# Attention loop: the next batch's projection placed between the scores and the values' product, and ScalarE's exponentials ahead of its copy of that product

**Profiler page.** One profiled execution on the slowest core, in us unless ns is written; L12 is line 12 of the kernel. 1 busy time (PEld: TensorE's weight loads), 2 busy tenths in 40 slices (PEclk: granted clock), 3 DMA queues, 4 the chain that ended last, 5 costly groups with the idle time before them and its releaser, 6 DMA issues.

```text
span 1327.9 us, 27598 instructions
## 1 busy us (share of the span) xinstructions
PE 1151.5 (87%) x6624; PEld 767.5 (58%) x6625; DVE 806.0 (61%) x2725; ACT 476.9 (36%) x1701; POOL 693.3 (52%) x615
## 2 busy tenths in 40 slices
PE   4998799699939976999999999999988379999992
PEld 2444465466614445777777777777765235555551
DVE  5988545244458985568877788788874223333332
ACT  3000212133301001656655556665555023333331
POOL 5774224155554723556666666666664315445441
PEclk9999789799979988999999999999997689999996
DMA  8347023566684403212222222222224335555557
GB/s 277 109 122 255 22 79 106 118 100 101 100 270 140 133 6 95 71 48 61 60 60 70 67 60 60 66 63 64 68 70 141 90 66 86 87 90 88 86 90 214
DMA packets 115847, 131.39 MB, mean 99 GB/s; under 512 B 14176, under 2 KB 101344, under 8 KB 115552
## 3 DMA queue, kind: packets, MB, share of 16 engines
q1 hardware_dynamic: 93152, 100.60, 26.3%
q0 software_dynamic: 21216, 28.93, 13.4%
q10 hardware_dynamic: 1440, 1.40, 0.6%
HBM read 65.75 MB, written 48.34 MB: 86 GB/s over the span
## 4 chain that ended last, share of the span: by engine, by line
PE 70%; issue 8%; DVE 7%; ACT 5%; DMA 5%; SPq 2%; POOL 2%; DVEq 0%; POOLq 0%; ACTq 0%
PE PS L1100 15%; PE PS L967 8%; PE PS L1221 8%; PE PS L1136 7%; PE PS L1170 7%; PE PS L966 4%; PE PS L1210 4%; ACT SCR L852 3%; PE PS L1182 2%; PE PS L1067 2%; PE PS L1164 2%; PE PS L1092 2%; PE PS L1109 2%; PE PS L1055 2%; DMA SCR<-stream 1%
## 5 line engine op out<-in xcount | busy, mean ns | idle before, releaser
L684 POOL DMA_INDIRECT stream<-SCR,row_tokens x114 | 177.1, 1553 | 211.4 <-ACT SCR L839 199.0
L1100 PE MATMUL PS<-WREG,SCR 128*128 x472 | 210.1, 568 | 7.9 <-ACT SCR L816 3.3
L852 ACT ACTIVATE SCR<-SCR 128x128 f32<-128x128 f32 x512 | 198.1, 389 | 16.6 <-DVE SCR L1642 16.5
L721 POOL TENSOR_TENSOR SCR<-SCR 128x512 f32<-128x512 f32 x128 | 133.8, 1065 | 87.4 <-DVE SCR L1655 86.6
L1170 PEld LDWEIGHTS PS<-SCR,WREG 128*128 128x128 f32 x1280 | 154.2, 196 | 37.8 <-issue 30.9
L1170 PE MATMUL PS<-SCR,WREG 128*128 128x128 f32 x1280 | 163.9, 283 | 4.3 <-DVE SCR L1632 3.3
L667 POOL DMA_INDIRECT rows_by_expert<-SCR,POS x96 | 95.3, 993 | 122.3 <-DVE POS L1462 89.1
L1585 DVE COPY SCR<-PS 128x256 f32<-128x256 f32 (+1 forms) x116 | 49.1, 423 | 174.5 <-PE PS L1109 174.5
L1100 PEld LDWEIGHTS PS<-WREG,SCR 128*128 128x128 f32 x472 | 82.0, 193 | 81.7 <-issue 65.3
L1221 PE MATMUL PS<-WOR,SCR 128*128 128x256 f32 x512 | 118.3, 385 | 0.0
L1136 PE MATMUL PS<-WREG,SCR 128*128 (+1 forms) x456 | 117.7, 380 | 0.0
(11 more groups left out here) (181 smaller groups left out, 1987.0 us busy)
## 6 DMA issues: line engine op xcount, KB each, us to landing
SCR<-SCR SPq DMA_DIRECT2D x320, 64.0 KB, 2.0
SCR<-rows_by_expert SPq DMA_DIRECT2D x120, 136.5 KB, 2.1
WREG<-in_w SPq DMA_DIRECT2D x32, 256.0 KB, 3.1
WREG<-in_gu SPq DMA_DIRECT2D x16, 352.0 KB
stream<-zrow SPq DMA_DIRECT2D x2, 2176.0 KB, 12.4
WOR<-toeplitz SPq DMA_DIRECT2D x32, 128.0 KB, 2.1
X<-stream SPq DMA_DIRECT2D x8, 512.0 KB, 7.3
SCR<-stream SPq DMA_DIRECT2D x8, 512.0 KB, 8.1
```

The lines of the kernel that those rows point to most:

```text
L684: g.indirect_dma_start(out=acc[n][u][:, :], out_offset=bass.IndirectOffsetOnAxis(ap=ids[u][:], axis=0), in_=yt[u], in_offset=None, compute ...
L721: g.tensor_tensor(s, s, rinv[i % 2][:, par, :].unsqueeze(2).to_broadcast([P, 4, P]), ALU.mult)\
L852: ins = a.activation(s, s, ACT.Exp, bias=nbias[i % 2][:, par, q:q + 1], scale=-1.0, accum_out=rs[i % 2][:, par, q:q + 1])
L1100: ins = mm(PS[:, 2 + u, 0:2 * inter], xTt[u][:, k, :], up[:, k, ds(e, 1), :].rearrange("p e j -> p (e j)"), start=(k == 0), stop=(k == 1))
```

**Old kernel.**

| what | before |
|---|---|
| median of 3 runs | 1330.65 us |
| profiled execution, its own time | 1329.53 us |
| profiled execution, span of the trace | 1327.9 us |
| TensorE matmul, busy in the span | 1151.5 us (87%) |
| VectorE | 806.0 us (61%) |
| GpSimd | 693.3 us (52%) |
| ScalarE | 476.9 us (36%) |
| share of TensorE in the chain that ended last | 70% |

**Task.**

```python
h = _rms(x, ln_w)
q = (h @ wq).reshape(B, S, NHEADS, HEAD_DIM)
k = (h @ wk).reshape(B, S, KVHEADS, HEAD_DIM)
v = (h @ wv).reshape(B, S, KVHEADS, HEAD_DIM)
q, k = _rope(q, k)
...
scores = jnp.einsum('bqhd,bkhd->bhqk', q, k) / np.float32(np.sqrt(HEAD_DIM))
scores = jnp.where(causal[None, None], scores, jnp.float32(-1e+30))
attn = jax.nn.softmax(scores, -1)
o = jnp.einsum('bhqk,bkhd->bqhd', attn, v).reshape(B, S, NHEADS * HEAD_DIM)
x = x + o @ wo
h = _rms(x, ff_ln_w)
logits = h @ wg
topv, topi = jax.lax.top_k(logits, TOP_K)
gate = jax.nn.softmax(topv, -1)
...
```

**Modification.** In the second to fourth step TensorE issues `proj` before `pv` instead of after it, `rank1` comes behind both, and ScalarE issues `exps` before `o_t`. The first step keeps its order, and so do VectorE, GpSimd and the DMA queue. No instruction is added or removed.

```diff
 # ScalarE, body(b)
-                    if there(before):
+                    if i == 0 and there(before):
                         o_t(b, i)
...
                     if i == 2 and there(b - 2):
                         side_copy(b, 4, RB[1]["RS"].rearrange("p b e -> p (b e)"), E)
                     if there(b):
                         exps(b, i)
+                    if i and there(before):
+                        o_t(b, i)
...
 # TensorE, body(b)
-                    if there(before):
+                    if i == 0 and there(before):
                         pv(b, i)
...
-                    if i == 2 and there(b - 2):
-                        rank1(b)
                     if i == 3 and there(b + 1):
                         proj(b + 1, 5)
                     if there(b + 1):
                         proj(b + 1, i + 1)
+                    if i and there(before):
+                        pv(b, i)
+                    if i == 2 and there(b - 2):
+                        rank1(b)
                     if i == 0 and there(b - 2):
                         logits(b)
```

**Forecast.** TensorE was taken to bound the attention loop before, and the loop through places, scatter and rotary sums after. Some 13 batches x 1.0 = 13 us, of which 11 kept, gave 1341 us; 8 chances in 10 between 1327 and 1350.

**Effect.** The kernel now needs 3.3% more time.

| | before | after |
|---|---|---|
| median | 1329.86 us (1327.81 to 1334.96, 4 runs) | 1375.74 us (1371.06 to 1376.8, 4 runs) |
| profiled span | 1327.9 us | 1369.4 us |
| TensorE matmul, busy | 1151.5 us | 1163.4 us |

The ratio is 1.0332 (95% interval 1.0294 to 1.037): slower, by 46 us. The span is 41.5 us longer; TensorE is busy 11.9 us more and idle 29.6 us more.

What follows compares the result with a forecast made beforehand.

Steps and rivals of the forecast that it cites:

- another path: Attention loop: late places, scatter and rotary sums delay the second step's bank; output projection about 1.0 us later per batch.
- the wait ahead of the second step's values' product: TensorE, second step: 0.89 us idle for ScalarE's copy of the transposes; the projection fills it, winning some 0.45 us per batch.
- would come 2.0 us later: Third step: place counts behind the projection make themselves, ScalarE's copy and VectorE's places 2.0 us later than 787.99.
- the last rotary sum in the next batch's first step: GpSimd, almost without a gap from its first scatter, passes about 1.5 us of delay to this sum, for which VectorE waits.
- The sum had 1.0 us per batch: Forecast net loss per batch: the second step's output projection begins about 1.0 us later than before.
- The predicted loop: Places, GpSimd's scatter and rotary sums, VectorE's rotary products, then TensorE's bank: sets the period, about 1.0 us more per batch.

**Why the prediction was right in direction and wrong in path and size.**

The main cause of the outcome: the place counts, moved behind the third step's projection and values' product, delay GpSimd's block of scatter, rotary sums and normalizations by 2 us, and in its new place that block keeps an operation of VectorE waiting for which TensorE waits in turn. VectorE's normalization of batch b + 2 took 4.1 us instead of 0.36, the residual sum behind it came late, and TensorE stood 3.1 us per batch ahead of the fourth step's last projection part, 36.8 us in all. With the counts alone put back the normalization took 0.36 us again and the kernel 1326.09 us, 0.999 (0.9964 to 1.0015) of the kernel before; with the counts alone moved it took 1360.13 us, 1.0242 (1.02 to 1.0284). The prediction had 1341 us, slower by another path; that the direction came out is in part luck.

That TensorE bounds the loop, and that the projection would fill the wait ahead of the second step's values' product, was right: the wait is gone there. Its size, 0.45 us per batch, was about right too: with the counts back nine of eleven batches took 31.2 us against 31.6. The two others took 32.7 us, and the whole time showed no gain.

That the counts, and VectorE's places (the row positions made from them), would come 2.0 us later was right: the places now wait 1.98 us for them.

The step that failed is the one after. The prediction let the late GpSimd meet VectorE in one place only, the last rotary sum in the next batch's first step. It moved GpSimd's block along the clock, but kept the durations of VectorE's operations beside it. The sum had 1.0 us per batch; the missing term is the normalization's 0.36 us that became 4.1, and TensorE's wait of 3.1 us behind it. The period went from 31.6 to 35.0 us and not to 32.6.

The predicted loop exists, but behind the larger one. In a kernel with counts as late as the change has them, but with the normalization issued while GpSimd is idle and the router's feature row written by ScalarE, the period was 32.3 us, VectorE waited 2.2 us for GpSimd's last rotary sum, and TensorE 0.36 us for VectorE's rotary products. Against 31.6 us that is 0.7 us where 1.0 was forecast. TensorE's larger wait there, 1.2 us for a copy of ScalarE behind the row, belongs to that kernel alone. Between those 32.3 us and the 34.15 us of the kernel in which VectorE still writes the row lies the rest: there that row's operation took 4.8 us beside GpSimd and TensorE waited 3.3 us for it. Moving the first victim away thus only brought up the second one: with the sum issued ahead of the normalization the kernel still took 1359.98 us, and the row's operation took 5.15 us there. It did so even with the counts back, in the two batches of 32.7 us: 5.10 us.

The trace before held a warning, though not at the normalization itself (362 to 412 ns in it). The row's operation had a median of 3124 ns and a shortest of 476, for one shape (instructions; ns shortest, median, longest; first and last start), and its long executions lay beside GpSimd's work. Its line, then timelines of VectorE and of GpSimd, before:

```profile
L1678 DVE SCALAR_TENSOR_TENSOR SCR<-X,rms,SCR x16: 476/3124/3207, 580.2 to 1042.4; 128x256 f32<-128x256 f32 x16
```

```profile
769.75 3.12 DVE L1678 SCALAR_TENSOR_TENSOR SCR<-X,rms,SCR 128x256 f32<-128x256 f32 x1
```

```profile
770.57 2.03 POOL L721 TENSOR_TENSOR SCR<-SCR 128x512 f32<-128x512 f32 x2
```

The one at 769.75 ended at 772.87, and GpSimd's normalizations at 770.57 + 2.03 = 772.60. There it cost nothing, as TensorE came for the row just then (772.93, without a wait).

The Trainium skill says under "SBUF: two separate sides" of the page "SBUF — State Buffer" that VectorE and GpSimd share one pair of ports, as an exclusive lock: whichever instruction starts first holds it for its whole length, and the other blocks fully. The Trainium skill says under "Who interferes with whom" of the same page that a tensor_scalar can enter a two-port mode and then contend for the pair, and that an operation of VectorE with two SBUF inputs contends with a GpSimd instruction that reads SBUF. The trace agrees in kind: the normalization is a tensor_scalar, the row has two inputs in SBUF, and beside GpSimd's sums and normalizations they took 4.1 and up to 5.15 us. On the length the measurement goes further: the Trainium skill has the lock held for one instruction, and here the normalization stood through four of GpSimd's, the longest of them about 1.3 us. What the runs show by themselves is that both operations end as GpSimd's stretch ends; that the ports hold them, and that the normalization ran in a two-port mode, no run here shows.

A second thing the prediction had no term for: in six of twelve batches the 16 matmuls behind the wait took 2.5 to 3.7 us instead of 2.05, in sum 6.5 us. In these six stretches the granted clock was 0.54 to 0.78 (0.54 is near the lower of its two levels, 1.2 of 2.4 GHz); in four of the batches with 2.05 us it was 1.00, and so it was throughout two batches before the change. TensorE had stood idle 3.1 us just before, in slow and in fast batches alike. With the values' product put back ahead of the projection in the fourth step the idle time was 2.1 us and six batches of twelve were slow again, and with the normalization early TensorE was idle 3.3 us per batch, ahead of two transposes and then 16 such matmuls, and the clock was 1.00 throughout the nine batches measured. So the runs do not tell what decides it.

Of the 46 us the counts alone make 32. The rest, what the other order adds once the counts are late, was not isolated. The slow matmuls are part of it: three batches of twelve with the counts alone moved, six with the whole change. A test of one piece did not settle it: with the values' product back ahead of the projection in the fourth step the kernel took 1366.17 us, a ratio of 1.0293 whose interval (1.0253 to 1.0333) overlaps that of the whole change.

**What to carry to other kernels.**

When a move delays one engine's block of work, lay the block in its new place over the other engines' operations, here VectorE's beside GpSimd's; an operation whose median lies far above its shortest time, at one shape, is a sign that they collide, though here the first victim showed no such sign before the move. Ask then who waits for that victim, since it costs nothing until somebody does. A small side task (here two small matmuls of counts) may pace a whole second engine, so it is not to be carried along when the large work around it is reordered.

**What the runs showed of the hardware that was not expected.**

An operation of VectorE that meets GpSimd's work can stand until a whole run of GpSimd's instructions is over: the normalization 4.10 us across four of them in the changed kernel, and the row's operation 5.15 us, against 0.48 us alone, with the residual sum issued ahead of the normalization. It need not be the whole run: in the trace before, the normalization's second operation (L1620, two inputs in SBUF) started at 795.01 beside two normalizations of GpSimd (794.55 to 796.82) and ended at 795.93 after 0.92 us, where it took 0.48 us in the changed kernel; the runs do not tell when an operation is let in between. Not every operation is hit: the residual sum, with one input in SBUF and one in PSUM, took 0.41 us in the trace before, at 795.85, while GpSimd's normalizations ran from 794.55 to 796.82. Nor was every GpSimd instruction a hindrance: the normalization's second operation (L1624), with two inputs in SBUF, took 0.48 us at 815.40 in the changed kernel, beside an indirect DMA of GpSimd (815.15 to 816.15).
